# First score operands by groups of heads on two queues, constant rows on chip, second x in the setup, dummy TensorE products

## The chip, the cores and the metric

The kernel runs on one core of one Trainium2 chip. The metric is the device time of one execution in microseconds; the median of three runs is given with the lowest and the highest.

## What is computed

A decoder layer over x of shape (8, 512, 256): self attention with a bias by relative position, a layer norm, cross attention on a context of the same shape, a layer norm, then a feed-forward step in which each token goes through the one of eight experts that its affinity picks, and a last layer norm. The change touches the self attention alone:

```python
qkv = x @ w_qkv.T                                  # 16 heads of 16 channels
scores = jnp.einsum('bhqd,bhkd->bhqk', q, k) * scale
scores = scores + compute_bias(N, N, rel_bias_table)   # by k - q, in 32 buckets
attn = jax.nn.softmax(scores, axis=-1)
out = jnp.einsum('bhqk,bhkd->bhqd', attn, v)
out = out @ w_proj.T + b_proj
x = _layernorm(x + out)
```

## The kernel before

Eight batches of self attention are followed by eight of cross attention and then by the tiles of the experts. Each batch is a loop over 16 blocks k. A block is one group of four heads g = k // 4 and one chunk of 128 keys c = k % 4. TensorE computes four score products (scores, line 553), VectorE adds the part of the bias that lies in a band around the diagonal (add_band, line 911), ScalarE takes the exponential (exps, line 819), and two blocks later TensorE weighs the values with it (weigh, line 567). Five PSUM banks are the seats of the scores. Between the blocks stand the projections of the next batch (prepare_self, line 716) and the end of the one before.

The order on each engine is the order of the code; the engines meet in semaphores that are written by hand. SyncE (SP) issues nearly all DMAs in one queue, so a wait on it holds everything behind it.

The score operands kst and qst have 128 rows. The lower 64 hold the even heads, the upper 64 the odd ones; along the free dimension are eight slots of 512 columns, slot i for heads 2i and 2i + 1. A product of one head is 64 rows deep: rows for the high and low parts of q and k (pair_rows, third_rows), rows for the constant bias far from the diagonal (far_rows), one constant row. The high and low parts come from the projections (project_qk on TensorE, line 593, high_qk on ScalarE, line 827, low_qk on VectorE, line 952), are stored to the scratch s_qk (store_parts, line 349) and loaded again in the layout of the rows (load_pair, line 356): eight DMAs for the four slots of a pair, which are two groups of heads. The score products of k = 0 and k = 8 wait for all eight of their pair.

The setup, ahead of the loop: GpSimd fills vals with ones and then the far rows of the bias (fill_far, line 1415); ScalarE's queue loads the far table and the constant rows krows and qrows, 256 KB each; VectorE copies krows into the eight slots of kst (line 1320) and GpSimd qrows into those of qst (line 1499). TensorE makes the bias row from the table (line 786), then projects q, k and v of batch 0 from xT. SP issues the loads in load_first (line 505): the table, xT, the weights; later the strip of the band (load_strip), the stores of the parts, the far rows, the first pair, the second x (line 533) into xT, the second pair, and load_rest (line 409): the bias of the output, x, the context, the output weights and ident. GpSimd waits for load_rest before it copies the last group of v, splits the context and the weights into high and low parts, and adds the bias to x (self_body, line 1460; lines 1411, 1413, 1382, 1439, 1441). x of batch b + 2 is loaded into later_xT, which lies in the memory of x2, and split by split_x (line 1443).

Of the kernel before, what the change touches and what calls it, by code (L numbers as in the profile page):

```python
# [86 lines left out]
def pair_rows(half):  # L87

    return slice(HALF * half, HALF * half + HALF, 2)


def third_rows(half):

    return slice(HALF * half + 1, HALF * half + HALF, 4)
# [30 lines left out]
def attention(nc, io, scratch, kst, qst, strip, split, raw0, w_hi0, w_lo0, plan, ident, minus_half, homes, early):  # L125
# [8 lines left out]
    with ctx:  # L134
# [80 lines left out]
        krows, qrows = x1[:].rearrange("p c n -> p (c n)")[:, 0:N], x1[:].rearrange("p c n -> p (c n)")[:, N:2 * N]  # L215
# [12 lines left out]
        ld_pair = [sem(f"ld_pair{i}") for i in range(PAIRS)]  # L228
        scored, biased, exped, summed, ot_read, on_ready = (sem(n) for n in (
# [30 lines left out]
        PAIR_LOADS = 8 * 16  # L260
# [86 lines left out]

        def sync_program(sp, exact):
# [7 lines left out]
            def load_pair(n, pair):  # L356
# [13 lines left out]
                for half in range(2):  # L370
                    for src, dst in ((k_from, kst), (q_from, qst)):
                        at = P * pair + HALF * half
                        each = src[:, at:at + HALF].rearrange("t (d s) n -> d t (s n)", d=D)
                        two = each if dst is kst else bass.AP(each.tensor, each[:, 0].offset, [each.ap[0], [0, 2], each.ap[2]])
                        sp.dma_start(dst[pair_rows(half), some, :].bitcast(F32), two).then_inc(ld_pair[pair], 16)
                        sp.dma_start(dst[third_rows(half), some, :].bitcast(F32), each[:, 0 if dst is kst else 1]).then_inc(ld_pair[pair], 16)
# [14 lines left out]
            def load_context(c):  # L391
                if c == 0:
                    sp.wait_ge(qk_mm, 8)
                else:
                    sp.wait_ge(v_ready, G * (B + c))
                sp.dma_start(cnat, io["ctx"][c].rearrange("(c p) n -> p c n", p=P)).then_inc(ld_c, 16)
# [44 lines left out]
            def self_body(b):  # L441
# [24 lines left out]
                if b < B - 2:  # L466
                    wait(sp, x_lo_ready, DC * b)
# [37 lines left out]
            def load_first():  # L505
# [13 lines left out]
                sp.wait_ge(st_rel, 16)  # L519
                load_strip(0)  # L520
# [32 lines left out]
        def tensor_program(pe, exact):  # L553
            def scores(n, k):
                g, c = divmod(k, NC)
                rows = SHIFT_ROW if n >= B and not exact else ROWS
                if k in (0, BLOCKS // 2):
# [183 lines left out]
            def peek(n):  # L741
# [3 lines left out]
                wait(pe, xt_lo, turns_before(BLOCKS * n))  # L745
                for pair in range(PAIRS):
# [71 lines left out]
        def scalar_program(act, exact):  # L818
# [86 lines left out]
        def vector_program(dve, exact):  # L905
# [453 lines left out]
        def gpsimd_program(pool, exact):  # L1359
# [83 lines left out]
            def split_x(b, d):  # L1443
# [5 lines left out]
                nc.gpsimd.tensor_copy(x_hi[:, d, :], later_xT[:, d, :]).then_inc(x_hi_ready, 1)  # L1449
                pool.wait_ge(x_hi_ready, DC * (b - 2) + d + 1)  # L1450
                nc.gpsimd.tensor_tensor(x_lo[:, d, :], later_xT[:, d, :], x_hi[:, d, :].bitcast(F32), ALU.subtract).then_inc(x_lo_ready, 1)
# [46 lines left out]
            for i in range(SLOTS):  # L1498
                last = nc.gpsimd.tensor_copy(qst[:, i, :], qrows)
# [526 lines left out]
def shape_constants():  # L2026
# [3 lines left out]
    krows, qrows = np.zeros((2, P, N), np.float32)  # L2030
    for half in range(2):
        for chunk in range(NC):
            krows[far_rows(half, 2 * chunk, 2 * chunk + 2), P * chunk:P * chunk + P] = 1
# [48 lines left out]
```

## Time and profile before

| | us |
|---|---|
| median of three runs | 947.84 (947.33 to 949.54) |
| the profiled execution | 949.65 |
| its span | 947.8 |
| first score product of batch 0, from the span's start | 28.70 |
| first score product of batch 1 | 76.68 |
| first score product of batch 2 | 119.67 |

The span is what the profiler sees of one execution; times in the trace are counted from its start. TensorE's matrix products are busy 869.4 us of it, ScalarE 748.4, VectorE 696.7 and GpSimd 334.7. A matrix product of 32-bit numbers shows as two instructions. The first 77 us hold the setup and batch 0; a batch of self attention behind it takes 43 to 43.5 us.

### The profile page before, as it was taken

How to read it: one execution, taken by the hardware profiler on the slowest of the kernel's cores; microseconds unless marked ns; L12 is line 12 of the kernel's file. 1: busy time of each engine (PE TensorE's matmuls, PEld its weight loads, DVE VectorE, ACT ScalarE, POOL GpSimd, SP SyncE). 2: the span in 40 equal slices, each digit the busy share in tenths (PEclk: the TensorE clock that was granted, in tenths of full speed). 3: DMA queues.
4: the chain of work that ended last, by engine and by line, in shares of the span. 5: the costliest groups of instructions: out<-in, count | busy, mean ns of one | idle time of the engine just before them, and what ended most of it. 6: DMA issues, size and time to landing. Idle time of an engine off the chain costs nothing. (4 is left out here: it accounts for less than half of the span.)

```text
span 947.8 us, 17056 instructions
## 1 busy us (share of the span) xinstructions
PE 869.4 (92%) x5535; PEld 485.2 (51%) x5535; DVE 696.7 (74%) x1821; ACT 748.4 (79%) x1417; POOL 334.7 (35%) x349
## 2 busy tenths in 40 slices
PE   6699999999999999999999999996169999999992
PEld 2233444444444433333333333333159999999992
DVE  6468888888888888356766776686438888888893
ACT  2578888888888888899999999993058788788880
POOL 5053223140513112011123222305343665665663
PEclk9799999999999999999999999998579999999997
DMA  7976588969595775866856686641273553554651
GB/s 235 298 209 179 157 264 227 284 204 246 184 261 178 201 224 143 217 200 175 189 136 157 154 189 154 126 112 45 71 262 112 196 215 127 206 212 143 228 205 38
DMA packets 77072, 174.45 MB, mean 184 GB/s; under 512 B 16973, under 2 KB 38211, under 8 KB 66884
## 3 DMA queue, kind: packets, MB, share of 16 engines
q1 hardware_dynamic: 70144, 158.44, 57.9%
q0 software_dynamic: 6496, 14.16, 4.2%
q8 instruction: 49, 0.80, 0.4%
q14 instruction: 63, 0.52, 0.2%
q10 hardware_dynamic: 320, 0.52, 0.2%
HBM read 124.05 MB, written 53.73 MB: 188 GB/s over the span
## 5 line engine op out<-in xcount | busy, mean ns | idle before, releaser
L825 ACT ACTIVATE probs<-sc 128x512 f32<-128x512 f32 x1024 | 528.8, 626 | 73.7 <-DVE sc L919 58.6
L919 DVE TENSOR_TENSOR sc<-sc,strip 128x308 f32<-128x308 f32 (+1 forms) x512 | 192.4, 430 | 72.2 <-PE sc L564 71.3
L564 PE MATMUL sc<-qst,kst 64*128 64x512 f32 (+1 forms) x1024 | 219.5, 456 | 9.6 <-DMA qst<-s_qk 7.1
L576 PE MATMUL ot<-probs,vals 128*32 128x512 f32 x1600 | 213.8, 606 | 0.6 <-issue 0.6
L564 PEld LDWEIGHTS sc<-qst,kst 64*128 64x128 f32 (+1 forms) x1024 | 96.9, 185 | 131.7 <-ACT probs L825 92.0
L1812 ACT ACTIVATE f_h_hi<-f_h_ps,par 128x384 fp32r<-128x384 f32 x104 | 60.7, 583 | 41.9 <-PE f_h_ps L1723 37.8
L1848 DVE TENSOR_TENSOR f_h_lo<-f_h,f_h_hi 128x384 fp32r<-128x384 f32 x104 | 58.6, 563 | 24.6 <-ACT f_h L1813 24.4
L1956 POOL DMA_INDIRECT out<-f_normed,f_put_ids x39 | 56.0, 1435 | 53.9 <-DVE f_normed L1883 45.1
L1943 POOL DMA_INDIRECT home<-s_x,get_ids x45 | 53.9, 1199 | 39.1 <-DMA get_ids<-s_tokens 19.9
L925 DVE STREAM_TRANSPOSE turned<-ot 128x512 f32<-128x512 f32 x50 | 35.4, 708 | 40.1 <-PE ot L576 36.1
L576 PEld LDWEIGHTS ot<-probs,vals 128*32 128x32 f32 x1600 | 31.5, 107 | 62.6 <-ACT probs L825 35.5
L1387 POOL TENSOR_SCALAR veps<-mv_self 128x4 f32<-128x4 f32 x8 | 1.9, 232 | 173.3 <-DVE mv_self L977 173.3
L1813 ACT ACTIVATE f_h<-f_h_ps,par 128x384 f32<-128x384 f32 x104 | 60.0, 577 | 0.0
L576 PE MATMUL ms<-probs,vals 128*32 128x512 f32 x448 | 59.5, 604 | 0.0
L1741 PE MATMUL f_y_ps<-w_hi,f_h_hi 128*128 128x256 f32 x168 | 47.2, 281 | 0.9 <-DVE f_h_lo L1848 0.9
L1741 PE MATMUL f_y_ps<-w_hi,f_h_lo 128*128 128x256 f32 x168 | 47.2, 281 | 0.0
L1741 PE MATMUL f_y_ps<-split,f_h_hi 128*128 128x256 f32 x168 | 47.2, 281 | 0.0
L1723 PE MATMUL f_h_ps<-f_xn_hi,w_hi 128*128 128x384 f32 x112 | 40.0, 357 | 3.5 <-DVE f_xn_lo L1835 2.0
L1376 POOL COPY vals<-home 128x256 f32<-128x256 f32 x32 | 12.3, 401 | 84.9 <-PE ot L576 44.5
L1741 PE MATMUL f_y_ps<-kst,f_h_lo 128*128 128x256 f32 x144 | 40.5, 281 | 0.0
L1741 PE MATMUL f_y_ps<-qst,f_h_hi 128*128 128x256 f32 x144 | 40.5, 281 | 0.0
L1840 DVE TENSOR_TENSOR qst<-f_raw,kst 128x1024 fp32r<-128x1024 f32 x28 | 34.4, 1229 | 8.2 <-ACT kst L1787 8.2
(184 smaller groups left out, 1678.6 us busy)
## 6 DMA issues: line engine op xcount, KB each, us to landing
s_qk<-w_hi SPq DMA_DIRECT2D x32, 512.0 KB, 5.5
strip<-in_w_all SPq DMA_DIRECT2D x16, 1024.0 KB, 8.6
f_raw<-in_w_all SPq DMA_DIRECT2D x14, 1024.0 KB, 6.2
s_x<-x SPq DMA_DIRECT2D x8, 1026.0 KB, 9.7
kst<-s_qk SPq DMA_DIRECT2D x32, 256.0 KB, 4.7
qst<-s_qk SPq DMA_DIRECT2D x32, 256.0 KB, 5.0
s_x_parts<-split SPq DMA_DIRECT2D x16, 512.0 KB, 3.1
kst<-s_ctx_parts SPq DMA_DIRECT2D x32, 256.0 KB, 4.8
```

Source lines behind the costliest of these rows:

```text
L564: nc.tensor.matmul(bank_of(n, k, j)[:], kst[at:at + rows, i, P * c:P * c + P], qst[at:at + rows, i, :], start=True, stop=True).then_inc(sc ...
L576: last = nc.tensor.matmul(sums_bank(n, g)[32 * j:32 * j + 32, :], vals[:, c, 4 * g + j, :], probs[:, k % KEPT, j, :], start=(c == 0), stop ...
L825: nc.scalar.activation(probs[:, k % KEPT, j, :], bank_of(n, k, j)[:], ACT.Exp, scale=scale).then_inc(exped, 1)
L919: nc.vector.tensor_tensor(bank[:, lo:hi], bank[:, lo:hi], band_backwards(rank_of(4 * g + j), at, hi - lo), ALU.add).then_inc(biased, 1)
L925: nc.vector.transpose(turned[:].rearrange("p q f -> p (q f)"), sums_bank(n, g)[:]).then_inc(ot_read, 1)
L1723: last = nc.tensor.matmul(h_ps[f % H_BANKS][:], w[s][:, 0, F * d + P * f:F * d + P * f + P], x[s][:, d, :], start=(n == 0), stop=(n == len ...
L1741: last = nc.tensor.matmul(y_ps[t][:], x[at][:, some], w[s][:, 1, col], start=(f == 0 and n == 0), stop=(f == FC - 1 and n == 2))
L1812: nc.scalar.activation(h_hi[at][:], h_ps[f % H_BANKS][:], ACT.Relu, bias=bias).then_inc(h_hi_ready, 1)
L1813: nc.scalar.activation(h[at][:], h_ps[f % H_BANKS][:], ACT.Relu, bias=bias).then_inc(h_full, 1)
L1848: nc.vector.tensor_tensor(h_lo[at][:], h[at][:], h_hi[at][:].bitcast(F32), ALU.subtract).then_inc(h_ready, 1)
L1943: nc.gpsimd.indirect_dma_start(out=rows[s][:, t, :], out_offset=None, in_=rows_of, in_offset=bass.IndirectOffsetOnAxis(ap=get_ids[s][:, ST ...
L1956: nc.gpsimd.indirect_dma_start(out=out_rows, out_offset=bass.IndirectOffsetOnAxis(ap=put_ids[:, STEP * t:STEP * t + 1].bitcast(U32), axis= ...
```

## The change

The rows of both halves are loaded together, so a load_pair has four DMAs in place of eight (PAIR_LOADS). In the setup the first pair is loaded in two steps, each for the two slots of one group of heads: the k rows of the first group from SP, its q rows from ScalarE's queue, all counted by a semaphore of their own (ld_first), then the second group from SP behind the other two stores of parts. Block k = 0 waits for the first step and k = 4 for the second. krows and qrows shrink to four columns and one, and the copies broadcast them. The second x goes into later_xT ahead of the strip, and the third into xT, behind the second pair; split_x of batch 2 reads xT. TensorE gets two dummy products of 128 x 512 on vals ahead of the table product and two behind it, into a bank that the first score product overwrites.

```diff
-        PAIR_LOADS = 8 * 16
+        PAIR_LOADS = 4 * 16
+        def load_rows(eng, src, dst, pair, some, landed):
+            first = some.start - SLOTS // 2 * pair
+            each = src[:, P * pair:P * pair + P].rearrange("t (d s) n -> d t s n", s=SLOTS // 2)[:, :, first:first + some.stop - some.start]
+            each = each.rearrange("d t s n -> d t (s n)")
+            two = each if dst is kst else bass.AP(each.tensor, each[:, 0].offset, [each.ap[0], [0, 2], each.ap[2]])
+            eng.dma_start(dst[PAIR_ROWS, some, :].bitcast(F32), two).then_inc(landed, 16)
+            eng.dma_start(dst[THIRD_ROWS, some, :].bitcast(F32), each[:, 0 if dst is kst else 1]).then_inc(landed, 16)
 def load_pair
-                for half in range(2):
-                    for src, dst in ((k_from, kst), (q_from, qst)):
...
+                load_rows(sp, k_from, kst, pair, some, ld_pair[pair])
+                load_rows(sp, q_from, qst, pair, some, ld_pair[pair])
 def load_context
-                    sp.wait_ge(qk_mm, 8)
+                    sp.wait_ge(x_lo_ready, DC)
 self_body of SP
-                if b < B - 2:
-                    wait(sp, x_lo_ready, DC * b)
+                if 0 < b < B - 2:
+                    if b == 1:
+                        sp.wait_ge(v_mm, 4)
+                        sp.wait_ge(ld_xT, 32)
+                    else:
+                        sp.wait_ge(x_lo_ready, DC * b)
 load_first
                 sp.wait_ge(st_rel, 16)
+                sp.dma_start(later_xT, io["xT"][1].rearrange("(c p) n -> p c n", p=P)).then_inc(ld_xT, 16)
                 load_strip(0)
...
                 sp.wait_ge(kst_rows, 1)
-                load_pair(0, 0)
+                sp.wait_ge(st_parts[1], 16)
+                load_rows(sp, qkp[0, 1], kst, 0, slice(0, 2), ld_first)
                 for i in range(2, 4):
                     store_parts(0, i)
-                sp.wait_ge(v_mm, 2)
-                sp.dma_start(xT[:], io["xT"][1].rearrange("(c p) n -> p c n", p=P)).then_inc(ld_xT, 16)
+                sp.wait_ge(st_parts[0], 16)
+                load_rows(sp, qkp[0, 1], kst, 0, slice(2, 4), ld_pair[0])
+                load_rows(sp, qkp[0, 0], qst, 0, slice(2, 4), ld_pair[0])
                 load_strip(1)
                 sp.wait_ge(kst_rows, 2)
                 load_pair(0, 1)
+                sp.wait_ge(v_mm, 2)
+                sp.wait_ge(ld_xT, 16)
+                sp.dma_start(xT[:], io["xT"][2].rearrange("(c p) n -> p c n", p=P)).then_inc(ld_xT, 16)
                 load_rest()
 TensorE
+                if n == 0 and k == 0:
+                    pe.wait_ge(ld_first, PAIR_LOADS)
+                elif n == 0 and k == NC:
+                    pe.wait_ge(ld_pair[0], PAIR_LOADS)
...
-                    return [(w_qkv, xT, d) for d in range(DC)]
+                    return [(w_qkv, later_xT if b else xT, d) for d in range(DC)]
...
+            def warm(times):
+                for _ in range(times):
+                    nc.tensor.matmul(sc[0][:], vals[:, 0, 0:4, :].rearrange("p h f -> p (h f)"), vals[:, 1].rearrange("p h f -> p (h f)"),
+                                     start=True, stop=True)
+            pe.wait_ge(cleared, 1)
+            warm(2)
             pe.wait_ge(ld_tab, 32)
             nc.tensor.matmul(ot[0:H, 0:SPAN], table, onehot, start=True, stop=True).then_inc(rel_mm, 1)
+            warm(2)
 ScalarE, behind the four high_qk(0, i)
+            act.wait_ge(qst_rows, 1)
+            act.wait_ge(st_parts[0], 16)
+            load_rows(act, qkp[0, 0], qst, 0, slice(0, 2), ld_first)
 VectorE and GpSimd
-                    last = nc.vector.tensor_copy(kst[:, SLOTS // 2 * part + i, :], krows)
+                    last = nc.vector.tensor_copy(kst[:, SLOTS // 2 * part + i, :].rearrange("p (c n) -> p c n", c=NC),
+                                                 krows.rearrange("p (c o) -> p c o", o=1).to_broadcast([P, NC, P]))
...
-                last = nc.gpsimd.tensor_copy(qst[:, i, :], qrows)
+                last = nc.gpsimd.tensor_copy(qst[:, i, :], qrows.to_broadcast([P, N]))
```

## Rows read from the trace of the kernel before

**Rows 1.** The page: span, TensorE's busy time, its granted clock in 40 slices.
```profile
span 947.8 us, 17056 instructions
...
PE 869.4 (92%) x5535; PEld 485.2 (51%) x5535; DVE 696.7 (74%) x1821; ACT 748.4 (79%) x1417; POOL 334.7 (35%) x349
...
PEclk9799999999999999999999999998579999999997
```

**Rows 2.** Timeline of TensorE, 0 to 78 us: start, duration, engine, line, operation, idle before.
```profile
3.95 1.63 PE L786 MATMUL ot<-probs 32*16 32x435 f32 x2 [3.95 <-DMA probs<-in_onehot]
8.29 9.57 PE L613 MATMUL ms<-xT,home 128*128 128x512 f32 x16 [2.71 <-DMA home<-in_w_qkvT]
17.88 3.69 PE L628 MATMUL ms<-home,xT 128*128 128x256 f32 x16
28.70 1.22 PE L564 MATMUL sc<-qst,kst 64*128 64x512 f32 x4 [7.14 <-DMA qst<-s_qk]
...
37.42 0.73 PE L564 MATMUL sc<-qst,kst 64*128 64x512 f32 x4
...
42.85 0.73 PE L564 MATMUL sc<-qst,kst 64*128 64x512 f32 x4
...
51.18 0.50 PE L564 MATMUL sc<-qst,kst 64*128 64x512 f32 x1
...
57.67 0.73 PE L564 MATMUL sc<-qst,kst 64*128 64x512 f32 x4
...
76.68 0.74 PE L564 MATMUL sc<-qst,kst 64*128 64x512 f32 x4
```

**Rows 3.** List of waits, all engines, 0 to 60 us: total, times, longest.
```profile
POOL vals L1376 <- DMA ident<-in_ident: 24.0, 1, 24.0
...
PE ms L613 <- DMA xT<-in_xT: 2.5, 1, 2.5
```

**Rows 4.** Busy time of each engine by stretch, granted clock, DMA share, GB/s.
```profile
8.20:13.20 5.00, 4.91 (x6) 2.19 (x7) 4.92 (x2) 0.60 (x1) 5.00 (x13) 1.00 0.77 166
...
21.60:26.90 5.30, 0.00 (x0) 0.00 (x0) 0.00 (x0) 0.60 (x1) 1.08 (x3) 1.00 1.01 226
26.90:37.10 10.20, 5.86 (x12) 2.03 (x12) 2.91 (x8) 3.35 (x7) 0.00 (x0) 0.50 1.05 344
...
54.20:57.60 3.40, 3.40 (x12) 1.17 (x4) 0.28 (x1) 1.75 (x4) 3.32 (x2) 0.50 1.11 277
...
20.00:27.00 7.00, 1.57 (x8) 1.04 (x6) 0.00 (x0) 1.07 (x2) 1.08 (x3) 0.99 0.96 222
28.00:32.00 4.00, 1.22 (x4) 0.53 (x4) 1.27 (x4) 1.97 (x4) 0.00 (x0) 0.50 1.05 403
```

**Rows 5.** Two lines of VectorE (ns min/median/max), then timelines of VectorE and GpSimd.
```profile
L1320 DVE CAST kst<-x x8: 418/425/5073, 6.4 to 16.7; 128x512 fp32r<-128x512 f32 x8
...
L935 DVE TENSOR_TENSOR normed<-turned,rden x64: 417/424/2294, 49.3 to 651.6; 128x256 f32<-128x256 f32 x64
...
12.71 0.69 DVE L954 TENSOR_TENSOR w_hi<-ms,w_hi 128x512 fp32r<-128x512 f32 x1
...
0.73 1.80 POOL L1495 MEMSET vals<- 128x2048 f32 x1 [0.29 <-POOLq L2075]
...
9.44 4.75 POOL L1499 CAST qst<-x 128x512 fp32r<-128x512 f32 x8
...
48.94 2.37 POOL L1413 TENSOR_TENSOR ctxT<-ctxT,ctx_hi 128x1024 fp32r<-128x1024 f32 x1
```

**Rows 6.** Timeline of SP's queue (issues of DMAs), then of ScalarE.
```profile
19.00 0.62 SPq L375 DMA_DIRECT2D kst<-s_qk  x1
...
23.45 0.59 SPq L376 DMA_DIRECT2D qst<-s_qk  x1
...
38.53 0.47 SPq L414 DMA_DIRECT2D ident<-in_ident  x1
...
30.04 2.07 ACT L825 ACTIVATE probs<-sc 128x512 f32<-128x512 f32 x4 [7.83 <-DVE sc L919]
```

More of the change, by code:

```diff
@@ L84, in spot @@
     return HALF * (h % 2), h // 2
[L87 to L94, printed above, removed]
+PAIR_ROWS, THIRD_ROWS = slice(0, P, 2), slice(1, P, 4)
 def far_rows(half, start, stop):
@@ L214, in attention @@
         earlier_f32 = xr[:, 2, 0:P]
-        krows, qrows = x1[:].rearrange("p c n -> p (c n)")[:, 0:N], x1[:].rearrange("p c n -> p (c n)")[:, N:2 * N]
+        krows, qrows = x1[:, 0, 0:NC], x1[:, 0, NC:NC + 1]
         rel_row = xr[0:H, 0:2, :].rearrange("p a b -> p (a b)")[:, 0:SPAN]
@@ L228, in attention @@
         ld_pair = [sem(f"ld_pair{i}") for i in range(PAIRS)]
+        ld_first = sem("ld_first")
         scored, biased, exped, summed, ot_read, on_ready = (sem(n) for n in (
@@ L369, in load_pair @@
                     no_far_rows(pair, some)
-                for half in range(2):
-                    for src, dst in ((k_from, kst), (q_from, qst)):
[L372 to L376, printed above, removed]
+                load_rows(sp, k_from, kst, pair, some, ld_pair[pair])
+                load_rows(sp, q_from, qst, pair, some, ld_pair[pair])
             def store_ctx(b):
@@ L556, in scores @@
                 rows = SHIFT_ROW if n >= B and not exact else ROWS
-                if k in (0, BLOCKS // 2):
+                if n == 0 and k == 0:
+                    pe.wait_ge(ld_first, PAIR_LOADS)
+                elif n == 0 and k == NC:
+                    pe.wait_ge(ld_pair[0], PAIR_LOADS)
+                elif k in (0, BLOCKS // 2):
                     pe.wait_ge(ld_pair[g // 2], PAIR_LOADS * (n + 1))
@@ L745, in peek @@
                 wait(pe, xt_lo, turns_before(BLOCKS * n))
+                if n == 0:
+                    pe.wait_ge(ld_first, PAIR_LOADS)
                 for pair in range(PAIRS):
@@ L1448, in split_x @@
                     pool.wait_ge(qk_mm, 4 * b)
-                nc.gpsimd.tensor_copy(x_hi[:, d, :], later_xT[:, d, :]).then_inc(x_hi_ready, 1)
+                from_xT = xT if b == 2 else later_xT
+                nc.gpsimd.tensor_copy(x_hi[:, d, :], from_xT[:, d, :]).then_inc(x_hi_ready, 1)
                 pool.wait_ge(x_hi_ready, DC * (b - 2) + d + 1)
-                nc.gpsimd.tensor_tensor(x_lo[:, d, :], later_xT[:, d, :], x_hi[:, d, :].bitcast(F32), ALU.subtract).then_inc(x_lo_ready, 1)
+                nc.gpsimd.tensor_tensor(x_lo[:, d, :], from_xT[:, d, :], x_hi[:, d, :].bitcast(F32), ALU.subtract).then_inc(x_lo_ready, 1)
             def peek(n):
@@ L2029, in shape_constants @@
     onehot = (bucket_of(REACH - v)[None] == np.arange(BUCKETS)[:, None]).astype(np.float32)[:, ::-1]
-    krows, qrows = np.zeros((2, P, N), np.float32)
+    krows, qrows = np.zeros((P, NC), np.float32), np.zeros((P, 1), np.float32)
     for half in range(2):
         for chunk in range(NC):
-            krows[far_rows(half, 2 * chunk, 2 * chunk + 2), P * chunk:P * chunk + P] = 1
+            krows[far_rows(half, 2 * chunk, 2 * chunk + 2), chunk] = 1
         krows[HALF * half + SHIFT_ROW] = 1
```

## The prediction

> **What bounds the kernel now.** I read the page first. One execution spans 947.8 us (949.65 us with what lies around it; the median of the three timed runs is 947.84, so a saving in the span is taken off 947.84 one for one). TensorE is busy 92% of the span, and its granted clock is lower only in the first two slices of 40, in two or three between 640 and 710 us and in the last [rows 1]. From the second batch on the attention loop has no TensorE wait over a few tenths, so only what stands ahead of it can be shortened by this change, and the question is how many us earlier the loop gets going.
>
> Then the list of waits of the first 60 us and TensorE's timeline: three places lose time. (1) The first score product (batch 0, block k=0) starts at 28.70, 7.14 us after the last product of the v projection, and what it waits for is the load of qst [rows 2]. (2) From k=0 (28.70) to k=2 (37.42) two blocks take 8.72 us, where the two blocks from k=2 to k=4 take 5.43 (37.42 to 42.85) [rows 2]. 2.5 us of this is a wait for the second x [rows 3], the rest is the clock: it stands at 0.50 from 26.9 to 37.1 [rows 4], since TensorE did nothing from 21.57 to 28.70. (3) k=8 to k=9 takes 6.49 us (51.18 to 57.67) and the blocks behind it 2.72: 19.01 us from 57.67 to 76.68 are seven blocks [rows 2]. There VectorE's divide took 2.29 us against a median of 0.42, beside a GpSimd subtraction that began just before it (48.94 to 51.31), and the clock was 0.50 again from 54.2 to 57.6 [rows 4, 5].
>
> **Part 1: dummy products.** Two stand ahead of the table product, two behind it. They need the GpSimd memset of vals, which ends at about 2.5 us [rows 5]. At the low clock six product halves take 4.91 us, so a whole one (two halves) 1.64; at the full clock sixteen halves of half the width take 3.69, so a whole one 0.92 [rows 2, 4]. Products that ran without a gap from 8.29 were slow to about 13.2 [rows 4]; started at 2.8 I expect the clock up at 7.8 or so. Then: two slow ones 2.8 to 6.1, the table (1.63 slow) to 7.7, two fast ones to 9.6. The table's result comes 2.1 us later than now (5.58), and the projections begin at 9.6 in place of 8.29, which the 2.71 us wait for their weights ended [rows 2]. The weights come earlier too, since 512 KB of constant rows leave the queues, but the dummies hide that. The eight q/k products then take 8 x 0.92 = 7.4 and end at 17.0, against 17.88 now: 0.9 us won. Bounds: 7.7 + 3.3 + 7.4 = 18.4 if the clock rises only behind the dummies (0.5 us lost), 16.2 if it rises at 6.
>
> **Part 2: constant rows made on chip.** The same 8 + 8 casts run, with a broadcast source. VectorE's take a median of 0.425 us, but one took 5.07 us while GpSimd ran its own eight without a gap (9.44 to 14.2) [rows 5]. That one was over when the first split needed VectorE (12.71 [rows 5]). Now the table comes 2.1 us later, so all four first casts start at about 8.7, and some of them wait for GpSimd till about 14.2. I count the first split as done by 15.7 in place of 13.4; TensorE's third q/k column waits for it, and the last q/k column ends at 19.1 in place of 17.86. So the two parts together are worth between +0.9 and -1.3 us; I take -0.5. If a broadcast source doesn't take the road on which the two engines exclude each other, it is +0.9.
>
> **Part 3: the first loads.** Now eight loads (1.5 MB) fill all four slots of a pair; the first is issued at 19.00, behind the landing of a store, the last at 23.45, one each 0.63 us, and the score product comes 5.25 us after the last issue [rows 2, 6]. Afterwards only the two slots of heads 0 to 3 are wanted first: four loads, 768 KB, two from SP and two from ACT. SP's start where they do now, at about 19.0 to 19.5, because the store ahead of them also lies behind the second x (512 KB, moved up the queue) and a strip that comes 2 us later. The two on ACT follow its last high part (about 19) and take 1.3 us of ACT, in front of the v evacuation at about 21, so nobody waits. Issue ends at 20.8 in place of 24.0: 3.2 us. The data: from 20 to 27 us the core moved 222 GB/s with the DMA engines at 0.96, from 28 to 32 it moved 403 at the same share [rows 4]; the slow stretch is that of loads into one half of the partitions. At 222, 768 KB take 3.5 us, 1.5 MB take 7.1; at 403 they take 1.9. Between the two I get a first score at 22.7 (fast data, SP on time) to 25.5 (slow data, late casts), and take 23.7: 5.0 us earlier than 28.70.
> The Trainium skill (SBUF — State Buffer, Door 1: The DMA port swizzle) says that partitions 0 to 63 reach only half of SBUF's ports, and all 128 reach twice as many. The trace's 222 against 403 agrees. By that rule the merged loads, which write both halves at once, go at the higher rate, and the first score lies at the early end of my bounds.
> The skill's DMA: Bandwidth & Descriptors (Issuing engines are not separate DMA queues) speaks against the second queue: it saves only the time to issue. Here that would be two issues, 1.3 us; I have counted no more than this.
>
> **Part 4: the second x in the setup.** It lands in later_xT long before 24 us, so the wait of 2.5 us goes. TensorE is idle only from about 21 to 23.7, less than the 5.3 us (21.6 to 26.9) after which the clock fell, so k=0 to k=2 runs at the full clock. Its cost is then at most the 5.43 of two later blocks, and at least the 3.6 of four score groups and projections without weighing; the exponentials of k=0 (2.07 us for four [rows 6]) free the seats for k=1, which gives 4.3. Saved: 8.72 - 4.3 = 4.4 us. With the third x taken from xT by split_x, nothing new is waited for; load_context(0) and the fourth x wait for events tens of us in the past.
>
> **Part 5: what is late next.** k=4 wants ld_pair[0]. Two stores of 512 KB and four loads of 768 KB stand between; by about 30 us they have landed, k=4 comes at 23.7 + 4.3 + 5.4 = 33.4. k=8 (at 41.5) wants the second pair, 1.5 MB, landed by 35 to 39. The last ones are load_rest (its last DMA, ident, is issued at 38.5 now, and GpSimd stood 24.0 us waiting for it [rows 3, 6]). Being behind fewer and quicker loads it lands at 40 to 45 in place of 47.4, that is at k=7 to k=9 in place of k=6. So GpSimd's subtractions miss the divide of k=6 (at 39) but may meet that of k=10 (at about 47). What the 3.77 us of place (3) become is between 0 and 3.77 saved; neither end is nearer to a row, and I take half, 1.9.
>
> **Later.** 31 load_pair calls issue four DMAs in place of eight. The score products wait for no load after the setup, so this is worth nothing, and nothing could be queued behind it.
>
> **Sum:** 5.0 + 4.4 + 1.9 = 11.3 us. 947.84 - 11.3 = **936.5 us**.
>
> **Rivals.**
> A. Clock falls after all, as it did at 54.2 behind a wait of only 0.9 us. Then k=0 to k=2 costs 8.72 - 2.54 = 6.2 (2.5 saved), and place (3) stays as it is: 5.0 + 2.5 = 7.5, 940.3 us. For it: the first blocks leave TensorE gaps. Against: 21.57 to 26.9 passed before it fell the first time. Chance 0.2.
> B. The loads go at the high rate, the casts don't collide, and place (3) goes: 6.0 + 4.4 + 3.8 = 14.2, 933.6 us. This is also what the port rule leads to. Chance 0.23.
> C. The change doesn't do what it says: dummies only delay, VectorE's casts starve and the first loads land hardly before 28 us. Only the second x (2.5) and some clock is won: 4.4, 943.4 us. Chance 0.08.
> D. Slower: load_rest, now behind the third x, lands so late that copy_v(0,3) holds TensorE's weigh at k=14. With the early start that block comes at about 58; a landing after that costs one for one, and from about 69 on the kernel is slower than before; at 74 it would be 953 us. In the trace the landing is at 47.4 and fewer bytes stand ahead of it than did. Chance 0.04.
> The forecast itself has 0.45.
>
> **How the numbers follow.** The range reaches from just below B (932.5) to above A (942.5); left out are C, D and the far ends of the others, about 0.2. What this kernel's runs can tell from no change is about 0.2%, 1.9 us: all cases but D and a scrap of C lie beyond it on the fast side: faster 0.94, same 0.02, slower 0.04.
>
> **What would show it.** First score product at 22.7 to 25.5 in TensorE's timeline, granted clock 1.00 there; k=2 some 4.3 us behind it; no wait on xT; a first k/q column at the full clock before 11; ident landing at 40 to 45; batch 1 starting at 65 to 67 in place of 76.68, and from there on every row shifted by the same amount. Wrong would be a lower clock at the first scores, a wait on qst at k=4, or a shift that shrinks after 77 us.

## The result, and the profile of the changed kernel

The changed kernel took 943.78 us (median of nine runs, 941.68 to 948.08), the kernel before 949.39 in the nine runs beside it (947.05 to 952.39): ratio 0.9953, interval 0.9941 to 0.9966. In a later session, against 23 runs of the kernel before (median 949.94), it was 942.83 and 0.9914 (0.9893 to 0.9936). So it is faster, by 4.5 to 8.2 us (1 - 0.9953 and 1 - 0.9914 of 947.84; the medians differ by 5.6 and 7.1), where 11.3 us were forecast; 936.5 and the range up to 942.5 were both missed. The profiled execution took 941.68 us and is the fastest of its nine, 2.1 us under their median.

The page of the changed kernel, to hold against [rows 1]:

```profile
span 939.9 us, 16952 instructions
...
PE 869.5 (93%) x5543; PEld 486.7 (52%) x5543; DVE 695.2 (74%) x1821; ACT 748.3 (80%) x1417; POOL 335.0 (36%) x349
...
PEclk9999999999999999999999999997579999999996
```

TensorE has eight matrix products and eight weight loads more (5543 against 5535 of each), which are the four dummies: sixteen instructions. And the low clock of the first two slices is nearly gone. That row does not show everything: the granted clock is given as 1.00 from the span's start, while the first products take twice as long as later ones of the same size. So up to the first fall the pace below is read from the durations. TensorE's timeline from 0 to 67 us answers to [rows 2]:

```profile
2.59 3.78 PE L802 MATMUL sc<-vals 128*128 128x512 f32 x4 [2.59 <-POOL vals L1523]
6.30 0.93 PE L808 MATMUL ot<-probs 32*16 32x435 f32 x2
7.16 1.98 PE L802 MATMUL sc<-vals 128*128 128x512 f32 x4
8.98 3.60 PE L625 MATMUL ms<-xT,home 128*128 128x512 f32 x8
14.96 3.70 PE L625 MATMUL ms<-xT,home 128*128 128x512 f32 x8 [2.39 <-DVE w_hi L980]
18.50 3.64 PE L640 MATMUL ms<-home,xT 128*128 128x256 f32 x16
25.63 0.73 PE L576 MATMUL sc<-qst,kst 64*128 64x512 f32 x4 [3.49 <-DMA kst<-s_qk]
...
30.68 0.73 PE L576 MATMUL sc<-qst,kst 64*128 64x512 f32 x4
...
44.44 1.03 PE L576 MATMUL sc<-qst,kst 64*128 64x512 f32 x4
47.45 0.73 PE L576 MATMUL sc<-qst,kst 64*128 64x512 f32 x4
...
66.47 0.74 PE L576 MATMUL sc<-qst,kst 64*128 64x512 f32 x4
```

Three steps make up the gain of the setup: the first score product at 25.63 in place of 28.70 (3.07), k=0 to k=2 in 5.05 in place of 8.72 (3.67), k=8 to k=9 in 3.01 in place of 6.49 (3.48). Batch 1 starts at 66.47 in place of 76.68: 10.2 us. Every later batch keeps that: the last starts at 603.61 in place of 613.81. But the span is only 7.9 us shorter (947.8 - 939.9). From the start of the last batch to the end of the span it is 336.3 us, and was 334.0: **2.2 us are given back behind the attention loop**, where the change edits nothing.

TensorE's idle times there, about 90 us behind the start of the last batch, the kernel before first, then the changed one:

```profile
704.50 0.44 PE L1723 MATMUL f_h_ps<-f_xn_hi,w_hi 128*128 128x384 f32 x1 [1.49 <-ACT f_h L1813]
```

```profile
696.08 0.69 PE L1751 MATMUL f_h_ps<-f_xn_hi,w_hi 128*128 128x384 f32 x1 [3.20 <-ACT f_h L1841]
```

and the stretches on both sides of that idle time (columns as in [rows 4]), again the kernel before first; the first row of the changed one is that of its first scores, for part 4 below:

```profile
699.40:704.40 5.00, 3.61 (x25) 3.37 (x23) 0.87 (x1) 1.96 (x4) 0.90 (x1) 1.00 1.01 408
704.50:708.40 3.90, 2.35 (x15) 2.15 (x15) 3.45 (x5) 3.90 (x8) 3.26 (x4) 1.00 1.01 397
```

```profile
26.90:30.20 3.30, 3.30 (x8) 1.28 (x6) 2.22 (x7) 2.92 (x7) 0.00 (x0) 0.50 1.09 272
...
692.70:696.00 3.30, 0.18 (x2) 0.00 (x0) 0.88 (x1) 1.97 (x4) 0.90 (x1) 0.98 1.03 430
696.00:699.20 3.20, 3.12 (x11) 3.12 (x12) 2.76 (x5) 3.20 (x7) 2.57 (x4) 0.50 0.85 295
699.40:710.00 10.60, 10.47 (x75) 10.27 (x74) 8.02 (x13) 9.47 (x17) 1.93 (x1) 1.00 0.12 32
```

TensorE idles 3.20 us there in place of 1.49, and behind it its clock is 0.50 for 3.3 us, which it was not before: 1.7 us of waiting, and slower work behind it. The slower work costs little in the end: from ScalarE's first use of the load named below (at 694.0, before at 702.4) to the end of the span it is 245.9 us in place of 245.4. TensorE waits for ScalarE, and ScalarE for a load. The waits of 680 to 715 us, before and then changed:

```profile
ACT kst L1787 <- DMA f_raw<-in_w_all: 3.7, 1, 3.7
```

```profile
ACT kst L1815 <- DMA f_raw<-in_w_all: 5.3, 1, 5.3
```

f_raw takes the weights of the second expert, two loads of 1 MB, issued from 81.5 us behind the start of the last batch in the changed kernel and from 81.2 before. The first cast of them begins 8.9 us after that issue; before it was 7.4. The list of DMA queues, from that issue to that cast, tells what shares the engines with the loads. Before:

```profile
q1 hardware_dynamic: 610, 2.41, 83.5%
...
f_raw<-in_w_all SPq DMA_DIRECT2D x2, 1024.0 KB, 5.8
```

Changed (queue, kind, packets, MB, share):

```profile
q1 hardware_dynamic: 681, 2.99, 87.1%
q8 instruction: 1, 0.02, 0.7%
```

One packet of q8 falls into the loads: 16 KB of instructions, fetched by the same DMA engines. That they are TensorE's own is an inference, and a firm one. From the start of the last batch to this packet TensorE starts 321 or 322 matrix products in the five traces of kernels without added instructions (before and e4, e5, e6, e11 below), 290 to 301 in the seven with sixteen added, and 383 or 384 in the two with 40 and 48 added (e10, e12), where it is another packet. The next experiments test whether the packet is the cause.

### The profile page after: what moved, and what is told of

It reads as the page before. It is cut to its first block and busy times, and to the rows that moved or that the text cites. A ratio compares the mean times of both kernels' runs of the same rounds, so it can differ in the third digit from the quotient of the medians.

```text
span 939.9 us, 16952 instructions
## 1 busy us (share of the span) xinstructions
PE 869.5 (93%) x5543; PEld 486.7 (52%) x5543; DVE 695.2 (74%) x1821; ACT 748.3 (80%) x1417; POOL 335.0 (36%) x349
## 5 line engine op out<-in xcount | busy, mean ns | idle before, releaser
L1876 DVE TENSOR_TENSOR f_h_lo<-f_h,f_h_hi 128x384 fp32r<-128x384 f32 x104 | 58.5, 563 | 24.7 <-ACT f_h L1841 24.5
L1769 PE MATMUL f_y_ps<-w_hi,f_h_lo 128*128 128x256 f32 x168 | 47.4, 282 | 0.4 <-issue 0.4
L1769 PE MATMUL f_y_ps<-split,f_h_hi 128*128 128x256 f32 x168 | 47.4, 282 | 0.0
L1769 PE MATMUL f_y_ps<-kst,f_h_hi 128*128 128x256 f32 x144 | 40.4, 281 | 0.0
```

Source lines behind the costliest of these rows:

```text
L1769: last = nc.tensor.matmul(y_ps[t][:], x[at][:, some], w[s][:, 1, col], start=(f == 0 and n == 0), stop=(f == FC - 1 and n == 2))
L1876: nc.vector.tensor_tensor(h_lo[at][:], h[at][:], h_hi[at][:].bitcast(F32), ALU.subtract).then_inc(h_ready, 1)
```

## The experiments

All were compared with the kernel before on the same chip. The table has, for each trace: first score product, k=0 to k=2, start of batch 1, start of the last batch, from there to the end of the span, and when behind that start the instruction packet is fetched (us). Between batch 1 and the last batch every kernel takes 537.0 to 537.3 us.

| kernel | first | k0-k2 | batch 1 | last batch | to the end | packet |
|---|---|---|---|---|---|---|
| before | 28.70 | 8.72 | 76.68 | 613.81 | 334.0 | 90.0 |
| changed | 25.63 | 5.05 | 66.47 | 603.61 | 336.3 | 85.3 |
| e1_changed_again | 25.60 | 4.14 | 65.86 | 602.87 | 338.4 | 85.1 |
| e2_casts_first | 31.55 | 6.30 | 73.72 | 610.80 | 340.2 | 85.6 |
| e3_second_x_late | 25.22 | 12.03 | 73.79 | 610.87 | 339.4 | 86.9 |
| e4_no_dummies | 25.56 | 6.06 | 67.42 | 604.55 | 335.0 | 90.9 |
| e5_before_again | 29.18 | 8.87 | 75.43 | 612.65 | 334.6 | 90.6 |
| e6_merged_only | 27.67 | 8.92 | 76.05 | 613.36 | 336.2 | 91.9 |
| e7_x_first | 25.29 | 6.19 | 67.28 | 604.53 | 336.8 | 86.9 |
| e8_casts_on_scalar_x_first | 25.35 | 4.99 | 66.86 | 604.05 | 337.7 | 87.9 |
| e9_before_tiny | 28.74 | 8.08 | 73.77 | 610.91 | 339.2 | 87.9 |
| e10_changed_shifted | 26.94 | 6.05 | 68.80 | 605.97 | 334.5 | 101.7 |
| e11_lean | 23.25 | 4.13 | 63.41 | 600.54 | 335.1 | 91.3 |
| e12_lean_warm | 23.66 | 4.14 | 64.31 | 601.49 | 335.9 | 103.1 |

**e1_changed_again**: the changed kernel, unedited.

> The changed kernel once more, nothing edited. Theory S (the saving of the setup stands in every execution, what is missing between the 10.2 us of batch 1 and the 4.5 us of the timed runs is lost behind the attention, where the first expert tiles start): batch 1 starts at 66 to 68 us again, and the distance from the start of the last batch to the end of the span differs from 336.3 by 1 us or more. Theory V (the setup itself varies, and the profiled execution was a lucky one in which the divide and GpSimd did not meet): batch 1 starts at 69 us or later, the rest is within 0.5 us of 336.3.

942.83 us, ratio 0.9914 (0.9893 to 0.9936). The gain of the setup comes again (batch 1 10.8 us earlier), and so does what is given back (4.4 us, against 2.2 in the first trace). VectorE's starved casts held TensorE 3.08 us here, and the clock fell and rose ahead of the first score (0.50 from 15.7 to 19.1), so that k=0 to k=2 ran at full clock in 4.14, near the 4.3 predicted.

**e2_casts_first**: VectorE's first casts ahead of the copy of the table.

```diff
-            dve.wait_ge(rel_mm, 1)
-            nc.vector.tensor_scalar(rel_row, ot[0:H, 0:SPAN], 1.0 / SELF_SCALE, None, ALU.mult).then_inc(rel_sb, 1)
...
                 last.then_inc(kst_rows, 1)
+                if part == 0:
+                    dve.wait_ge(rel_mm, 1)
+                    nc.vector.tensor_scalar(rel_row, ot[0:H, 0:SPAN], 1.0 / SELF_SCALE, None, ALU.mult).then_inc(rel_sb, 1)
```

> VectorE's first four casts of krows stand ahead of its wait for the table. If the casts that starve beside GpSimd (4.12 us for the first, 2.39 us of wait on TensorE) set the first score product, it comes 2.4 us earlier (23.2). If the landing of the second store of parts sets it (issued at 15.4, landed at 21.5), the wait on TensorE goes all the same but the first score product comes only 0 to 1 us earlier (24.6 to 25.6), since that store stands behind the second x and the strip in the queue. Batch 1 then starts by as much earlier than 66.5.

948.49 us, 0.9982 (0.9958 to 1.0005): nearly all of the gain gone, where it was expected to grow or stay. The traced execution took 952.83, 4.3 us over the median, so its times are those of a bad case. The casts waited for their rows until 6.4, starved beside GpSimd's until 12.7 and held the table's copy until 12.6 (7.3 in the changed kernel). Its store, the strip, the second x and the stores of k and q stand behind each other on SP, so the first k load was issued at 26.63. So the first score hangs on when the table is copied.

**e3_second_x_late**: the load of the second x back behind the first score loads.

```diff
-                sp.dma_start(later_xT, io["xT"][1].rearrange("(c p) n -> p c n", p=P)).then_inc(ld_xT, 16)
                 load_strip(0)
...
                 load_rows(sp, qkp[0, 0], qst, 0, slice(2, 4), ld_pair[0])
+                sp.dma_start(later_xT, io["xT"][1].rearrange("(c p) n -> p c n", p=P)).then_inc(ld_xT, 16)
```

> The second x is issued behind the second group of the first pair, not ahead of the strip. If its 512 KB ahead of the stores delay the first score product, that comes at about 24.3 in place of 25.6. The projection in block 0 then waits for x, which lands at about 31: k=1 at 32 to 33 in place of 27.8, batch 1 at 70 to 71. If x costs nothing where the change put it, the first score product stays at 25.6.

951.54 us, 1.001 (0.9996 to 1.0024): the whole gain is gone. Its timeline of TensorE:

```profile
25.22 0.73 PE L576 MATMUL sc<-qst,kst 64*128 64x512 f32 x4 [1.44 <-DMA qst<-s_qk]
32.62 2.07 PE L625 MATMUL ms<-x,home 128*128 128x512 f32 x2 [6.67 <-DMA x<-in_xT]
```

The early second x is the largest piece of the change: with all else in place batch 1 starts 7.9 us later without it than in e1. A part of the 7.9 is that x now stands behind more loads than in the kernel before, and is waited for 6.67 us in place of 2.54. What the early x costs the first score, 0.4 us (25.60 against 25.22), is less than two traces of one kernel differ by (e5).

**e4_no_dummies**: the four dummy products taken out.

```diff
-            pe.wait_ge(cleared, 1)
-            warm(2)
             pe.wait_ge(ld_tab, 32)
...
-            warm(2)
             pe.wait_ge(ld_x, 16)
```

> The changed kernel without its four dummy products. If they pay: the projections start at 7 to 8.3 at the low clock, end later than 18.5, and the first score product comes at 26 to 27, k=0 to k=2 longer than 5.05 us; batch 1 at 68 to 69 in place of 66.5. If they only stand in the way (the casts and the stores set the pace): the table comes 2 us earlier, the casts do not starve, the first score product is at 25 or earlier and the time is the same or better by up to 1 us.

941.95 us, 0.9908 (0.9886 to 0.9929), the same as e1. Without them TensorE's clock is low at the first scores again (0.50 from 24.5 to 31.3) and k=0 to k=2 takes 1.0 us more than in the changed kernel and 1.9 more than in e1, but the first score is not later (25.56), and the end takes 335.0 us in place of 336.3 and 338.4. The dummies earn 0.9 to 1.7 us up to the last batch and lose it behind the loop. Timelines of e4, TensorE:

```profile
8.32 10.05 PE L625 MATMUL ms<-xT,home 128*128 128x512 f32 x16 [3.58 <-DMA home<-in_w_qkvT]
...
25.56 1.22 PE L576 MATMUL sc<-qst,kst 64*128 64x512 f32 x4 [3.49 <-DMA kst<-s_qk]
```

**e5_before_again**: the kernel before, unedited, as a measure of what a repeat gives.

> The kernel before once more. Its setup should repeat: first score product at 28 to 29, batch 1 at 76 to 77. In five traces of the changed kernel and its variants the distance from the start of the last batch to the end of the span was 335.0 to 340.2 us, in the one trace of the kernel before 334.0. Theory N (this distance varies from execution to execution whatever the kernel): here it is again anywhere from 334 to 340. Theory C (the change makes the part behind the attention longer, by 2 to 3 us): it is within 0.5 us of 334.0.

950.83 us, 1.0014 (1.0002 to 1.0027). Two sets of runs of one kernel differ by 0.14% although the interval leaves 1 out, so a difference of about 1 us says nothing here. The first score lay at 29.18 and batch 1 at 75.43, so places of the setup move by up to 1.3 us from trace to trace. Most of that is place (3) of the prediction: k=8 to k=9 took 4.23 us here, 6.49 in the trace before, and 6.68 and 3.78 in e6 and e9, which have the old setup too.

**e6_merged_only**: the kernel before with its eight loads of a pair merged into four across both halves of the partitions, nothing else.

```diff
-                for half in range(2):
-                    for src, dst in ((k_from, kst), (q_from, qst)):
-                        at = P * pair + HALF * half
...
+                for src, dst in ((k_from, kst), (q_from, qst)):
+                    each = src[:, P * pair:P * pair + P].rearrange("t (d s) n -> d t (s n)", s=SLOTS // 2)
```

> The kernel before with one edit: each load_pair writes both halves of the rows in one DMA, four in place of eight. If the 222 GB/s of the loads into half of the partitions held the first score product up, 1.5 MB land 3 us sooner and four issues go: first score product at 24 to 26 in place of 28.70, and the second x, behind them in the queue, is there sooner as well: batch 1 at 69 to 73. If only issues are saved (2.5 us) it is at 26.2. From batch 1 on every batch takes what it took before, within 0.1 us.

951.13 us, 1.0016 (1.0004 to 1.0028): no gain. The first score came 1.0 to 1.5 us earlier (27.67 against 28.70 and 29.18), but the wait for x stayed (2.61 us, 2.54 before), and batch 1 at 76.05 lies between the two traces of the kernel before. From 21 to 24 us the core moved 330 GB/s, where the kernel before moved 235 with its loads into half of the partitions. The Trainium skill (SBUF — State Buffer, Door 1: The DMA port swizzle) has twice the ports for all 128 partitions; the trace agrees in kind, with 1.4 times the rate. But the transfer was not what the first score waited for most.

**e7_x_first**: the second x behind the weights on SP, ahead of the waits for the table.

```diff
                 sp.dma_start(w_qkv[:, :, 2 * C:3 * C], weights[:, :, 2 * C:3 * C]).then_inc(ld_wv, 16)
+                sp.dma_start(later_xT, io["xT"][1].rearrange("(c p) n -> p c n", p=P)).then_inc(ld_xT, 16)
...
-                sp.dma_start(later_xT, io["xT"][1].rearrange("(c p) n -> p c n", p=P)).then_inc(ld_xT, 16)
```

> The changed kernel with the second x issued right behind the weights, where the DMA engines then move under 100 GB/s from 8 to 11 us, in place of ahead of the strip. If x in front of the strip and the stores delays the landing of the stores of parts, the k rows are issued 1.3 us earlier (20.3 in place of 21.6 or 20.3 in place of the 20.3 to 21.6 seen so far: 19 to 20.3) and the first score product comes at 24 to 24.5 in place of 25.6. If the casts on VectorE alone set it, it stays at 25.6.

942.46 us, 0.993 (0.9916 to 0.9943). Batch 1 at 67.28: alone it wins nothing that shows. But TensorE's pace doubled only at about 10.8 here, by the durations: the second pair of dummies took 3.44 us, 1.98 in the changed kernel. So two things changed in this trace. The packet falls into the loads as in the changed kernel, and the first use comes 8.9 us behind their issue; TensorE idles 1.78 us, and its clock stays at 1.00 behind that (columns as in [rows 4]):

```profile
697.70:701.00 3.30, 2.34 (x15) 2.14 (x15) 2.86 (x5) 3.30 (x7) 2.66 (x4) 1.00 0.87 298
```

**e8_casts_on_scalar_x_first**: e7, and the first four casts of constant rows on ScalarE.

```diff
+            act.wait_ge(ld_rows, 32)
+            for i in range(SLOTS // 2):
+                last = nc.scalar.activation(kst[:, i, :].rearrange("p (c n) -> p c n", c=NC),
+                                            krows.rearrange("p (c o) -> p c o", o=1).to_broadcast([P, NC, P]), ACT.Copy)
+            last.then_inc(kst_rows, 1)
```

> x right behind the weights, and the first four casts of krows on ScalarE, which is idle from 3.4 to 10.9 us and did not wait for GpSimd anywhere in the traces. If VectorE's starved casts (the third q/k column waits 2.4 to 3.1 us for the first split) and the queue ahead of the stores are the two causes of the late first score product, it comes at 21.5 to 22.5 in place of 25.6, batch 1 at 62 to 63, and the time is 3 us below the changed kernel's. If only one of them counts, it is as in e7.

943.59 us, 0.994 (0.9926 to 0.9953). The starvation is gone: ScalarE's four casts took 2.18 us from 6.66, and so were over when GpSimd began its eight at 8.87, and the sixteen q/k halves ran without a wait. But all four dummies and the table ran at the low pace, the q/k projections began at 11.42, and the time didn't move. It was the dummies again that stood ahead of everything, which e11 shows.

**e9_before_tiny**: the kernel before, with four products of eight columns (sixteen instructions) at its start, made from the cleared vals. They took 1.88 us in the trace, from 2.59, while the table was still on its way, and put the table product off by 0.45 us.

```diff
+            def tiny(times):
+                for _ in range(times):
+                    nc.tensor.matmul(sc[0][:, 0:8], vals[:, 0, 0:4, :].rearrange("p h f -> p (h f)"), vals[:, 1, 0, 0:8],
+                                     start=True, stop=True)
+
+            pe.wait_ge(cleared, 1)
+            tiny(4)
```

> The kernel before with four products of eight columns ahead of the table product, that is 16 more instructions on TensorE, as many as the dummies of the change, and nearly no work. Theory F (instruction fetch: in the four traces without the extra instructions a 16 KB instruction packet of 1.0 to 1.1 us runs on one DMA engine at 90.0 to 91.9 us behind the start of the last batch, in the six with them at 85.1 to 87.9, inside the load of the second expert's weights, whose first use then comes 8.6 to 9.1 us behind its issue in place of 7.4 to 7.6): here that packet is at 85 to 88, the first use at 8.6 to 9.1, and the distance from the last batch's start to the end 336.3 to 340 in place of 334.0 to 336.2; the kernel is 2 to 4 us slower than before. Theory W (the long part behind the attention is of the dummies' work or of the earlier start): packet and distance stay as before, and the time too.

952.92 us, 1.0031 (1.0019 to 1.0043): **3 us slower for sixteen instructions with almost no work in them**, three times what the repeat of the unedited kernel was off by (e5), and although its last batch began 2.9 us earlier than in the trace of before. Its windows and queues of the loads' time:

```profile
699.00:704.70 5.70, 2.97 (x22) 2.73 (x20) 0.93 (x1) 2.02 (x4) 0.94 (x1) 1.00 1.02 411
705.00:708.30 3.30, 3.30 (x14) 3.30 (x14) 2.86 (x5) 3.30 (x7) 2.83 (x3) 0.50 0.78 265
...
q1 hardware_dynamic: 684, 3.01, 88.1%
q8 instruction: 1, 0.02, 0.7%
```

It is the picture of the changed kernel: the packet falls into the loads, TensorE idles 2.77 us, the clock falls to 0.50. The first use of the loads comes 9.0 us behind their issue in place of 7.4. That is 1.6 of the 5.2 us that the part behind the loop is longer than in the trace of before; 1.5 lie ahead of the issue and 2.1 behind the first use.

**e10_changed_shifted**: the changed kernel with ten more such products (forty instructions) behind the v projection, so that the packets fall at another place.

```diff
                     project_v(0, i, t)
+            tiny(10)
             pe.wait_ge(ld_far, 32)
```

> The changed kernel with ten products of eight columns behind the v projection, 40 more instructions on TensorE, where it waits for the first loads anyway. Theory F: the instruction packet goes ahead of the weights' load (before 81 us behind the last batch's start), the first use of those weights comes 7.4 to 7.6 us behind their issue, the distance from the last batch to the end is 334 to 336, and the kernel is 2 to 3 us faster than the changed one (940 to 941 where that has 943). Theory W: the distance stays at 336.3 to 340, the time at that of the changed kernel.

942.83 us, 0.9928 (0.991 to 0.9945). Windows and queues of the same place:

```profile
692.00:697.10 5.10, 3.61 (x25) 3.37 (x23) 1.27 (x2) 2.00 (x4) 0.91 (x1) 1.00 1.02 416
697.20:701.00 3.80, 2.29 (x15) 2.10 (x15) 3.38 (x5) 3.80 (x8) 3.16 (x4) 1.00 1.01 397
...
q1 hardware_dynamic: 611, 2.41, 86.0%
...
f_raw<-in_w_all SPq DMA_DIRECT2D x2, 1024.0 KB, 5.9
```

No q8 packet, the clock stays at 1.00, and 334.5 us to the end, as before the change: the end is mended. The time is not: 940 to 941 were expected and missed. In the trace the first score came at 26.94: all dummies ran at the low pace, as in e8, and the table and all behind it were later. Whether the added products have a part in that is open; they stand behind the point where the clock was late.

**e11_lean**: e8 without the dummies.

```diff
-            pe.wait_ge(cleared, 1)
-            warm(2)
...
-            warm(2)
```

> Second x right behind the weights, first four casts on ScalarE, no dummy products: no more instructions on TensorE than before. Theory F: packet at 90 to 92, distance 334 to 336. The table comes at 5 us, so strip and stores are ahead: first score product at 24 to 25, blocks 0 to 2 at the low clock (6.0 us), batch 1 at 66 to 67; 939 to 941 us. Theory W: 940 to 941 as well, from the dummies that are missing, but then with e10 at 943.

938.66 us, 0.9881 (0.9861 to 0.99), faster than both kernels. Its timelines of TensorE and then SP:

```profile
3.14 1.62 PE L806 MATMUL ot<-probs 32*16 32x435 f32 x2 [3.14 <-DMA probs<-in_onehot]
7.86 9.63 PE L625 MATMUL ms<-xT,home 128*128 128x512 f32 x16 [3.09 <-DMA home<-in_w_qkvT]
...
23.25 0.73 PE L576 MATMUL sc<-qst,kst 64*128 64x512 f32 x4 [2.06 <-DMA kst<-s_qk]
...
13.07 2.72 SPq L356 DMA_DIRECT2D s_qk<-w_hi  x2
...
18.33 0.62 SPq L348 DMA_DIRECT2D kst<-s_qk  x1
```

Against e8 it differs by the dummies alone: taking them out is worth 3.4 us at batch 1 and 2.6 behind the loop (the packet is at 91.3 again). The clock stays up with no dummy at all; TensorE waits 2.06 us ahead of the first score, where it waited 3.49 in e4 and the clock fell.

**e12_lean_warm**: e11 with two dummies behind the table and ten products of the v projection's operands behind it, two wide and eight tiny.

```diff
             nc.tensor.matmul(ot[0:H, 0:SPAN], table, onehot, start=True, stop=True).then_inc(rel_mm, 1)
+            pe.wait_ge(cleared, 1)
             warm(2)
...
                     project_v(0, i, t)
+            tiny(2, 512)
+            tiny(8)
```

> As e11, with two dummy products behind the table (none ahead of it), and two of 512 and eight of eight columns behind the v projection: 48 more instructions. The clock stays up through blocks 0 to 2 (4.1 to 5.0 us in place of 6.0), batch 1 at 64 to 66. Theory F: packet out of the weights' load, distance 334 to 336, 938 to 940 us, the fastest so far. Theory W: distance 336.3 or more.

939.04 us, 0.9884 (0.9863 to 0.9905), the same as e11. The first use of the loads comes 7.4 us behind their issue, as with no added instructions, and the dummies earn nothing ahead of the loop (batch 1 at 64.31 against 63.41).

**What follows together.** Seven traces have the packet at 85.1 to 87.9 us behind the last batch's start, and take 338.3 us to the end on average (336.3 to 340.2); seven have it at 90.0 us or later, and take 335.1 (334.0 to 336.2). The part behind the loop in three pieces, means and ranges in us:

| | last batch to the issue of the loads | issue to first use | first use to the end |
|---|---|---|---|
| packet at 85.1 to 87.9 | 82.7 (81.6 to 83.9) | 8.85 (8.50 to 9.01) | 246.8 (245.6 to 248.6) |
| packet at 90.0 or later | 82.2 (81.3 to 83.3) | 7.45 (7.36 to 7.52) | 245.4 (245.2 to 245.7) |

Only the middle piece belongs to the packet in the loads: 1.4 us, with a wide gap between the groups. The first piece differs by 0.4 us, less than its spread in either group; it is what makes the sums of single traces touch (336.2 and 336.3). The last differs by 1.4, and in it too the groups lie apart in one respect. In each of the seven traces with sixteen instructions more, and in none of the others, TensorE stands 0.2 to 0.7 us at the products of f_y_ps near the end and waits for nothing that the profile shows. In the changed kernel, from 850 us on:

```profile
PE f_y_ps L1769 <- issue: 0.4, 1, 0.4
```

That this is a fetch as well is likely and not shown. The larger part of the 1.4 is of three traces (e2, e3, e9: 247.5 to 248.6; the other four 245.6 to 246.0); in e2 and e3 the clock is 0.50 for some 6.8 us about 703 to 712, in e9 the cause is open. A short fall of the clock behind the loads costs nearly nothing: with one (changed kernel, e1, e8) the last piece is 245.9 to 246.0, without one (e7) 245.6, and e4 has one (696.9 to 700.2) without the packet and takes 245.6.

The rivals for what is given back were that it hangs on how early the loop starts, or on the second x or the loads. e9 speaks against both: a kernel with the old setup and old loads gives as much back when it has sixteen instructions more; e10, e11 and e12 speak for the packet from the other side. So the sixteen instructions are shown as the cause, and the packet for 1.4 us of it.

## Why the prediction was wrong

**The step that failed** is "Later": "nothing could be queued behind it", and with it "from there on every row shifted by the same amount". The rows are shifted by 10.2 us up to the last batch, and by 7.9 at the end; in the means of the groups 3.2 us are lost. I had looked for what the moved loads could delay, and counted the dummies by their time alone. Sixteen instructions in TensorE's stream also move the places at which its code is fetched, and one fetch came to lie in a load that ScalarE waits for, and TensorE behind it: 1.4 of the 3.2 us. Of the rest some 0.4 us stand at a second place near the end, and the remainder is open. The sign named for being wrong, a shift that shrinks after 77 us, is what came, at about 690 us.

**Part 3, first score: 5.0 predicted, 3.07 measured.** The mechanism was half right. The step that missed is that SP's score loads "start where they do now, at about 19.0 to 19.5": they were issued at 21.58 (20.3 in e1). SP's queue of the changed kernel:

```profile
7.89 0.33 SPq L515 DMA_DIRECT2D s_rel<-xr  x1
...
9.44 0.39 SPq L522 DMA_DIRECT2D x<-in_xT  x1
9.87 1.86 SPq L552 DMA_DIRECT2D strip<-s_rel  x2
14.93 0.96 SPq L356 DMA_DIRECT2D s_qk<-w_hi  x2
16.00 2.15 SPq L529 DMA_DIRECT2D qst<-s_far  x2
21.58 0.62 SPq L348 DMA_DIRECT2D kst<-s_qk  x1
```

The table's store is behind the dummies, and the 512 KB of x now move at the same time as the strip and the k and q stores. With x ahead, the first casts on ScalarE and no dummies the first load was issued at 18.33, and the score came at 23.25 (e11), close to the 23.7 of the forecast. Fewer of these three do not bring it there: e7 (x ahead) issued it at 20.44, e4 (no dummies) at 21.02, e8 (x ahead and ScalarE's casts) at 20.32. The kernel with x ahead and no dummies, but the casts left on VectorE, was not run. So the size of the merged loads' effect, 1.0 us in e6, was the smaller part, and the position of SP's loads the larger.

**Part 1 and 2.** TensorE's pace doubled at about 6.3 (the four halves from 2.59 took 3.78 us, the four from 7.16 only 1.98), earlier than the 7.8 predicted, but VectorE's casts did starve. VectorE, then GpSimd, in the changed kernel:

```profile
7.95 6.36 DVE L1346 CAST kst<-x 128x512 fp32r<-128x512 f32 x4
14.23 1.27 DVE L980 TENSOR_TENSOR w_hi<-ms,w_hi 128x512 fp32r<-128x512 f32 x2
...
8.87 5.15 POOL L1527 CAST qst<-x 128x512 fp32r<-128x512 f32 x8
```

The first split was done at 14.9 (15.7 predicted), and the last q/k column ended at 18.7 (19.1 predicted). With a broadcast source the casts starved as they had without. I had counted the two parts at -0.5; the column came 0.8 us later than the 17.88 of before. Right in kind and near in size.

**Part 4: 4.4 predicted, 3.67 measured.** The wait for x went. The clock did fall at 26.9, for 3.3 us, after a wait of only 3.49 us, although I had argued that 5.3 us were passed before it fell the first time. That is rival A in part: it cost 0.9 us (5.05 against the 4.14 of e1, where the clock had fallen and risen ahead of the scores), not the 1.9 of the rival.

**Part 5: 1.9 predicted, 3.48 measured**, from 0 to 3.77 possible. ident landed at 47.0, not at 40 to 45, so GpSimd started at 47.08, at k=9 (its list of waits):

```profile
POOL vals L1403 <- DMA ident<-in_ident: 23.1, 1, 23.1
```

The landing stayed where it was (47.4 before) while the blocks came earlier, so the divide of k=6 met no subtraction: 0.41 us at 42.55. I took the half because I saw no row for either end; that nearly the whole came was luck, since it came by a landing that didn't move where I expected one that did. The size is soft too: against e5, where this place took 4.23 us, the same 3.01 is 1.2 won.

**The sum** of the setup, 10.2 us, was thus 1.1 under the 11.3 forecast, with errors of both signs (-1.9, -0.7, +1.6). The spans of the two traces of the changed kernel are 7.9 and 6.6 us shorter than that of before: what is missing from 11.3 is mostly the loss behind the loop, 2.2 and 4.4. The medians gained less than the first trace, 5.6 us, since that trace is of the fastest execution of its nine; what the slower ones lose no trace shows. A smaller part is the base: 947.84, a median of three, was 1.6 us below the median of nine and 2.1 below that of 23; by the ratio this has no effect. Of the rivals, C (943.4) lies nearest by number, but not by cause: its few us were to come from late first loads, and these cost 1.9, not 7. D didn't come; load_rest was early enough.

## What to carry to other kernels

Count what an edit adds to an engine's stream in instructions too, not only in time: a kernel with sixteen more and no purpose for them was 3 us slower, and 1.4 to 1.6 us of that was a 16 KB fetch that had moved into a load that was waited for. Compare rows not only up to where the change's effect ends but to the last row of the trace, as the first thing. And before warming an engine, ask what it does to the first real result on that engine: the table's 435 columns stood at the head of a chain of stores and loads, and with the second x ahead of them, the first casts on ScalarE and no dummies the same change was worth 11 us in place of 4.5 to 8.2.

## What the runs showed that I had not expected

- When an instruction fetch of one packet, 16 KB at 0.95 to 1.3 us on one DMA engine, falls into two loads of 1 MB, their first use comes 1.4 us later (8.50 to 9.01 us after the issue in all seven such traces, 7.36 to 7.52 in the seven others).
- The same four dummies from 2.59 us were followed by TensorE's full pace from about 6.3 in the changed kernel, from about 10.8 in e7, and only behind them, past 11.4, in e8 and e10. What decides this no run shows.
- Behind waits of 3.49 us (changed kernel), 3.08 (e1) and 2.96 (e8) the clock fell to 0.50; behind 2.54 it fell in e3 (at 16.2), behind 2.39 it didn't in the changed kernel (1.00 from 15.0 to 26.8), nor behind 2.06 in e11. In e10 it fell behind 2.26, with ten products of eight columns just ahead. So the wait alone does not tell.
- VectorE's four fp32 casts beside GpSimd's eight took 6.36 us in place of 1.42 (at 15.43, alone). It is not the eight alone that hold them: in the kernel before the four ended at 12.63, so the one of 5.07 us began at 7.56 at the latest, while GpSimd ran its small casts of the far rows and its eight began at 9.44. ScalarE's four took 2.18 us, but they were over before GpSimd's eight began.
